# Score pass of a graph attention kernel: 25 blocks written out in place of a loop over block pairs

### Which function is being tuned?

```python
q = x @ Wq.T + bq; k = x @ Wk.T + bk; v = x @ Wv.T + bv   # per node, 8 heads of 32
e = edge_attr @ We.T                                      # per edge
k_e = k[src] + e
v_e = v[src] + e
alpha = einsum('ehc,ehc->eh', q[dst], k_e) / sqrt(32)     # the scores
...                                                       # segment softmax, weighted sum
x = x + gnn(xn) + mix(xn)                                 # mix runs beside the score pass
x = x + ffn(layernorm(x))
```

### What was edited?

`each` calls the body once for every block with the block number as a Python integer, so that all 25 blocks are straight code on every engine, without a jump. Where a block number was a register it is now a constant: waits, one-hot bias columns, the destination of the stores, the rows of the node tiles. Addresses that come from the walk table are still read from registers. The order semaphore of VectorE and ScalarE is cleared after each block, 25 times, where it was cleared after each pair, 13 times. The work, buffers and lags are the same.

```diff
+        def each(n, body, order=()):
+            for b in range(n):
+                body(b, b % 2)
+                for o in order:
+                    o.reset()
...
-                twice(sp, NB, b_body)
+                each(NB, b_body)
...
-            b_body(0)
-            with pool.Fori(1, NB) as b:
+            for b in range(NB):
                 b_body(b)
...
-            twice(pe, NB, b_body)
+            each(NB, b_body)
...
-            twice(act, NB, b_body, (order,))
+            each(NB, b_body, (order,))
...
-            twice(dve, NB, b_body, (order,))
+            each(NB, b_body, (order,))
```

### What does the profiler show before the change?

How to read it: one execution, slowest core, us unless ns; L and a number is a source line. 1 busy time by engine, 2 the same in 40 slices (tenths; PEclk the granted TensorE clock), 3 DMA queues, 4 the chain that set the end, 5 groups by cost and what they waited for, 6 DMA issues and landing times.

```text
span 3835.1 us, 71780 instructions
## 1 busy us (share of the span) xinstructions
PE 3300.5 (86%) x16862; PEld 2543.5 (66%) x16863; DVE 3039.9 (79%) x6686; ACT 1457.9 (38%) x3785; POOL 1179.7 (31%) x1012
## 2 busy tenths in 40 slices
PE   4997989899899889889896277777767999999999
PEld 3775666666666656656665244444447999999999
DVE  6776888888898788888888899999975666666665
ACT  1222333333333333333332211111115777777776
POOL 1224666666666666666662000000000000000000
PEclk9997998899998999899998599999988999999999
DMA  7447999999999999999996366666640000000000
GB/s 170 120 119 211 275 278 266 262 274 265 269 274 269 253 262 270 256 267 272 251 278 181 110 178 180 178 179 179 179 122 6 15 13 16 11 16 13 14 16 9
DMA packets 583606, 649.77 MB, mean 169 GB/s; under 512 B 193314, under 2 KB 459706, under 8 KB 582983
## 3 DMA queue, kind: packets, MB, share of 16 engines
q1 hardware_dynamic: 375153, 407.79, 38.2%
q0 software_dynamic: 201808, 232.37, 23.1%
q10 hardware_dynamic: 6409, 7.46, 0.6%
HBM read 483.66 MB, written 162.77 MB: 169 GB/s over the span
## 4 chain that ended last, share of the span: by engine, by line
PE 40%; DVE 20%; issue 17%; DMA 12%; SPq 4%; DVEq 4%; ACT 2%; ACTq 0%; POOL 0%; POOLq 0%; another core or an unknown queue 0%
PE psum L602 9%; PE psum L604 9%; PE psum L603 9%; DMA weights<-kv_tab,idx 4%; DVE region_x L1482 4%; DMA region_s<-in_dst 3%; DVE part L1309 3%; PE psum L797 2%; PE psum L673 2%; PE psum L664 2%; DVE weights L1295 2%; DMA ve_d<-weights 2%; DVE kv_more L1295 1%; PE psum L727 1%; DMA ve_d<-region_r 1%
## 5 line engine op out<-in xcount | busy, mean ns | idle before, releaser
L578 POOL DMA_INDIRECT weights<-kv_tab,idx x450 | 548.9, 1220 | 426.0 <-ACT idx L954 144.7
L797 PE MATMUL psum<-region_s 125*125 125x264 f32 x1800 | 511.6, 407 | 158.7 <-DVE region_x L1482 148.8
L664 PE MATMUL psum<-we,weights 64*125 64x256 f32 x1800 | 540.1, 423 | 102.8 <-DVE region_r L1295 39.9
L960 ACT ACTIVATE weights<-region_s 125x250 f32<-125x250 int32 x450 | 227.2, 505 | 939.9 <-DMA region_s<-in_dst 645.6
L673 PE MATMUL psum<-region_x,weights 125*125 x1800 | 552.6, 433 | 0.0
L797 PEld LDWEIGHTS psum<-region_s 125*125 125x125 f32 x1800 | 303.3, 188 | 366.8 <-issue 224.1
L1543 DVE TENSOR_TENSOR parts_h<-region_s,parts_h 128x500 fp32r<-128x500 f32 x400 | 269.8, 679 | 311.2 <-ACT parts_h L1064 283.8
L1060 ACT ACTIVATE region_s<-psum,bns 128x250 f32<-128x250 f32 x800 | 403.4, 555 | 286.0 <-PE psum L604 286.0
L664 PEld LDWEIGHTS psum<-we,weights 64*125 64x125 f32 x1800 | 315.5, 195 | 294.0 <-issue 249.0
L673 PEld LDWEIGHTS psum<-region_x,weights 125*125 125x125 f32 x1800 | 323.3, 200 | 194.6 <-issue 163.2
L578 POOL DMA_INDIRECT kv_more<-kv_tab,idx x300 | 364.8, 1216 | 157.2 <-issue 92.6
(11 more groups left out here) (233 smaller groups left out, 7134.0 us busy)
## 6 DMA issues: line engine op xcount, KB each, us to landing
region_s<-ve_d SPq DMA_DIRECT2D x450, 256.0 KB, 2.8
ve_d<-weights SPq DMA_DIRECT2D x225, 256.0 KB
region_s<-in_dst SPq DMA_DIRECT2D x450, 125.0 KB
ve_d<-kv_more SPq DMA_DIRECT2D x150, 256.0 KB
weights<-in_attr_t SPq DMA_DIRECT2D x450, 62.5 KB
ve_d<-region_r SPq DMA_DIRECT2D x75, 256.0 KB
kv_tab<-region_s SPq DMA_DIRECT2D x50, 224.0 KB
weights<-kv_tab,idx POOLq DMA_INDIRECT x450
```

What stands on the lines that cost most here:

```text
L578: nc.gpsimd.indirect_dma_start(kg[r][0:T, w, :], None, kv_tab, bass.IndirectOffsetOnAxis(idx[:, r, w:w + 1], 0)).then_inc(gathered[r], 16)
L664: last = mm(psum[0:T, s % 2, w * D:(w + 1) * D], att_b[:, s % RP, w * T:(w + 1) * T], we[:, :], start=True, stop=True)
L797: last = mm(bank, hot[:, s % RA, w, :], pv[:, s, w, 0:PV], start=(w == 0), stop=(w == 1))
```

### What were the times without the change?

| what | value |
|---|---|
| time, median of 3 (lowest to highest) | 3834.99 us (3827.12 to 3839.58) |
| profiled execution, its own time | 3837.01 us |
| its span | 3835.1 us |
| PE, DVE, ACT, POOL busy | 3300.5, 3039.9, 1457.9, 1179.7 us |
| data moved | 649.77 MB, mean 169 GB/s |
| HBM read, written | 483.66 MB, 162.77 MB |

### Faster or slower?

Change in run time: -1.3%.

The kernel with the written-out score pass takes 3786.73 us (median of 4 runs, 3782.34 to 3793.22), the kernel before on the same chip 3837.28 us (3827.12 to 3843.2): a ratio of 0.9872, 95% interval 0.9844 to 0.99. The predicted time was 3780 us.

What follows compares the result with a forecast made beforehand. Transfers bound the score pass, VectorE close behind; 40 to 45 us saved at jumps and perhaps 10 us by constants, less a few us at most for semaphore clears, made about 3780 us, range 3735 to 3815 us.

Steps and rivals of the forecast that it cites:

- What bounds the stage: Score pass: bound by transfers, DMA engines full at 270 GB/s from 520 to 1000 us, VectorE close behind, 412.6 of 480 us.
- 4 us for each of 11 jumps: Score pass, jumps back every two blocks and exits: about 4 us lost at each of some 11, 40 to 45 us.
- 10 us from constants in place of registers: Every engine of the score pass: constants in place of register sums shorten issue a little, perhaps 10 us in all.
- The extra clears of the order semaphore: Score pass: clearing the order semaphore more often costs a few us at most.
- Fetching the code anew: Jump back of the score pass: waits without visible cause, up to 8.2 us on ScalarE, read as engines refetching their code.
- The way to the other side: Straight code fetched under full DMA engines: 4 us stall at all 25 blocks, 14 more stalls, 56 us, 3890 us; thought unlikely.

### Why was the prediction right?

**The main cause.** In the looped kernel SyncE, ScalarE and VectorE each stand still for 4.5 to 8 us at each of ten jumps back, because the code behind the jump has to be fetched anew. The trace has the branch itself: the next instruction came 2.8 to 6.5 us behind it on these three engines, with one or two packets of instructions fetched in between and within 0.11 us on TensorE and GpSimd, whose loops are in the same pass. The buffers between the engines do not cover such a stop: gathers are not issued, the traffic falls from 270 to 160 GB/s, and VectorE, which works 86% of the time, starves. This costs 5 to 6 us per jump, 50 us of 3837 (3786.73 us after, ratio 0.9872). Written out, the pass has no such stops; in the profiled executions it got 55.0 us shorter, and that is all of the gain between them (54.7 us).

**What bounds the stage: as far as the runs show, right.** The prediction said that transfers are the bound, with VectorE behind, and that a jump counts only where the transfers run dry. The rate from 520 to 1000 us rose from 270 to 280 GB/s with the same bytes moved; between two jumps it had been 280 before too (1030 to 1130 us), and the blocks without a jump did not get shorter (66.5 us before, 67.5 after). No run told the transfers' limit apart from VectorE's, which works 89% of the time now.

**4 us for each of 11 jumps: a little small.** There are ten jumps back, and they cost 5.1 us each by the median times and 5.5 us by the two profiled executions; leaving the loop cost nothing, the next instruction of all three came within 0.04 us. The estimate counted the bytes missing in 20 us around one jump and VectorE's idle time in 10 of them; the blocks that end at a jump were 6.4 us longer than their neighbours, of which the neighbours won back 1.0 us.

**10 us from constants in place of registers: not found.** With registers in 20 of the 25 blocks but a single jump on each engine the kernel took 3802.16 us, ratio 0.9909. Of the 15 us above the changed kernel about 10 lie in the block at the one jump; at most 8 us are left for registers, within what single blocks scatter. The extra clears of the order semaphore, put at a few us, were some 24 instructions of about 0.05 us each in the trace; no run tried them alone. So the sum came out right with the jumps some 6 to 11 us too small and the 10 us for constants not there: that the two nearly cancel was luck.

**Fetching the code anew: right, and now shown.** With loops on TensorE and GpSimd alone, 33 jumps in all, the kernel took 3777.58 us, ratio 0.9856: a jump as such costs nothing measurable. TensorE fetched one 16 KB packet between 600 and 1950 us there, and 44 when written out. When its loop body was ten blocks long it did stop at its jump, and that one jump, at which the others stopped too, made the block 77.0 us long where the other 19 took 67.4. Where one of the three engines stops, one or two 8 KB packets of instructions fall into the stop. The Trainium skill, "Runtime: NRT & Kernel Launch", section "Instruction fetch mechanics", says that prefetch is sequential and that a taken branch out of the window that is held forces a fetch before the engine can go on; the trace agrees, with stops of 4.5 to 8 us here. The same section gives TensorE room for 2048 instructions and most others for 512. As an estimate from that page, TensorE's two-block body (about 1140 recorded instructions, those of its sequencer among them) fits and one of ten blocks (about 5680) does not, which agrees with the packets. For the other engines that room of 512 does not tell by itself what is held: bodies of 325 (ScalarE), 448 (SyncE) and 507 (VectorE) recorded instructions were fetched anew at every jump, and in the expert stage of the same kernel bodies of 191 (ScalarE) and 206 (VectorE) jumped back within 0.26 us, with 6 packets of 8 KB from 2950 to 3800 us in all.

**The way to the other side: rightly thought unlikely.** Straight code that stalls at every block would have meant 3890 us. It fetches in order while it runs: the longest wait of ScalarE's index copy without a releaser was 2.0 us, and the engines other than TensorE fetched 92 packets of 8 KB between 600 and 1950 us where the loops fetched 162.

**What the prediction did not see: the stops are not added up, and one is nearly enough.** With the loop back on ScalarE alone the kernel took 3833.96 us, on VectorE alone 3826.2 us, on SyncE alone 3820.52 us: up to 47, 39 and 34 us of the 50 came back. With ScalarE alone written out it took 3829.32 us, 9 us less than before. The engines reach the jump one after the other, each at its own distance in the ring of buffers, and the same gap meets each of them about when it has its own stop to make: around one jump SyncE stood from 998 to 1005 us, ScalarE from 1006 to 1014, VectorE from 1019 to 1024, just when ScalarE's gap in the gathers would have left it without data anyway. That such a gap reaches VectorE the run with ScalarE's loop alone shows: there VectorE had no jump and worked only 2.10 of 5 us behind ScalarE's stop. The first idea of the study, that ScalarE's stop is the one that costs, fell with these runs.

**What stays open.** Whether the full DMA engines are what makes a fetch slow was not tried: no engine with a long body jumps in this kernel where the traffic is low. Nor was it separated how much of the 5.5 us is TensorE's lower clock after the gap.

### What carries over to other kernels?

In this kernel a hardware loop was free for an engine that still held the start of the body when it jumped, and cost a stop of 3 to 7 us between the branch and the next instruction for one that did not. Count the instructions of the body, those of the sequencer too: here 206 and fewer were held and 325 and more were not on the engines other than TensorE (taking these as alike, which no run tried), while TensorE held 1300 and did not hold 5680. Look in the trace for idle time without a releaser that comes at the period of the loop, and for instruction packets inside it. In a pipeline over several engines such stops may be paid almost once and not added up, so write out all engines whose bodies are too long: doing one alone won 9 us of 50 here. Short bodies, or the long body of an engine that can hold it, can stay loops, which gave the shortest time of this study (3777.58 us) with less code.

### What was new of the hardware?

- The engines hold different amounts of code. In recorded instructions per iteration, TensorE kept bodies of about 1140 (two blocks of the score pass) and 1300 (two blocks of the expert stage), and with 5680 (ten blocks) its next instruction came 6 us behind the branch; SyncE, ScalarE and VectorE refetched 448, 325 and 507; ScalarE and VectorE kept 191 and 206, and GpSimd kept 77. Where between these the limits lie no run shows.
- A stop of the score pass held one or two instruction packets of 8 KB. Around the jump at 1010 us they began 1.6 to 3.6 us apart and took 0.3 to 0.5 us each, and the engine's next instruction came 1.5 to 2.0 us after the second began.
- A jump back whose target was held was followed by the next instruction after 0.06 to 0.11 us on TensorE and GpSimd in the score pass, and after 0.21 to 0.26 us on ScalarE and VectorE in the expert stage.
- Writing code out lowered the number of 8 KB instruction packets in the pass, from 162 to 92 between 600 and 1950 us: a loop that is refetched at each jump fetched more than straight code did.
- After the gap around one jump TensorE's granted clock fell to its lower level, 1.2 GHz: 0.54, 0.50 and 0.59 in the three stretches of 5 us from 1010 us on, after TensorE had been busy only 2.95 of the 5 us before. A group of four matmuls then took 2.07 us, where at 2.4 GHz it took 1.10 us. The mean granted clock of the run rose from 0.936 to 0.945 with the jumps gone.
